# One-hots split over three engines, and a bank opened by one column, in a graph network's message stage

### Which function is being tuned?

```python
we = weight[src] * exp_e                       # one number for each edge
sum_w_exp = segment_sum(we, dst, N)
a = we / sum_w_exp[dst]
z = einsum('ed,hdk->ehk', hihj, Wg) + bg       # [E, 128]
z = silu(bn(z, g_gamma, g_beta))
msg = (a[:, :, None] * z).reshape(E, -1)
h = segment_sum(msg, dst, N)                   # the message stage
out = bn(h, n_gamma, n_beta) + x
```

### What was edited?

The bank is opened by a product of one column, at column 387 of the bank, in place of one of columns 0 to 386. VectorE builds 6 one-hots of a half in place of 7, POOL 8 in place of 9, and ScalarE the last 2: |node - iota|, then relu(1 - that) over both, then a copy scaled by the weight, with a wait on its own semaphore after each of the three steps. They are built behind the SiLU of the next half but one, and PE waits for them ahead of its fifteenth product.

```diff
--- before.py
+++ after.py
@@ -1418,6 +1418,9 @@
 
 
 
+        BY_SCALAR = 2
+        places_flat = small[:].rearrange("p k w -> p (k w)")[:, 0:BY_SCALAR * P]
+        places = places_flat.rearrange("p (u k) -> p u k", k=P)
         s_v, s_root, s_wide, s_silu, s_exp, s_sums = (sem(n) for n in ("bn_steps", "bn_root", "bn_wide", "bn_silu", "bn_exp", "bn_sums"))
         mean, var, scale_r, shift_r = (rows[:, k, :] for k in (RT0, RT1, RT2, RT3))
         z_stats = bank[5]
@@ -1477,15 +1480,16 @@
 
 
         s_z = [sem(f"msg_z{h}") for h in range(2)]
-        s_scaled, s_bn, s_msg, s_pool_onehot, s_read = (sem(n) for n in (
-            "msg_scaled", "msg_bn", "msg_ready", "msg_pool_onehot", "msg_group_read"))
+        s_scaled, s_bn, s_msg, s_pool_onehot, s_read, s_act_onehot = (sem(n) for n in (
+            "msg_scaled", "msg_bn", "msg_ready", "msg_pool_onehot", "msg_group_read", "msg_act_onehot"))
         no = 5
         items0 = no * NI
         z_in = work_flat[:].rearrange("p (h u f) -> p h u f", h=2, f=F)
 
         msg = [b[:, h * HALF:(h + 1) * HALF, :] for b in (ring, zbuf[:].rearrange("p h u f -> p (h u) f")) for h in range(2)]
         MSGS = len(msg)
-        BY_VECTOR = 7
+        BY_VECTOR = 6
+        FROM_SCALAR = HALF - BY_SCALAR
         GW = M_GROUP * SCW
         z_scale, z_shift = bank[7][:, 0:F], bank[7][:, SCW:SCW + F]
         group_sums, all_sums = psum[:, 0:M_BANKS, 0:GW], psum[:, :, 0:GW]
@@ -1511,7 +1515,7 @@
                 for q in range(HALVES):
                     if q >= 2:
                         pool.wait_ge(s_prod, items0 + (q - 1) * HALF)
-                    for u in range(BY_VECTOR, HALF):
+                    for u in range(BY_VECTOR, FROM_SCALAR):
                         last = build(nc.gpsimd, q, u)
                     last.then_inc(s_pool_onehot, 1)
 
@@ -1551,8 +1555,27 @@
                     m = msg[q % MSGS][:, :, 0:F]
                     nc.scalar.activation(m, m, ACT.Silu).then_inc(s_msg, 1)
 
+                def one_hots(q):
+                    if q >= 2:
+                        act.wait_ge(s_prod, items0 + (q - 1) * HALF)
+                    for k in range(BY_SCALAR):
+                        col = q * HALF + FROM_SCALAR + k
+                        last = nc.scalar.activation(places[:, k, :], iota_col[:], ACT.Abs, bias=dl_tab[:, col:col + 1], scale=-1.0)
+                    last.then_inc(s_act_onehot, 1)
+                    act.wait_ge(s_act_onehot, 3 * q + 1)
+                    nc.scalar.activation(places_flat, places_flat, ACT.Relu, bias=ones[:, 0:1], scale=-1.0).then_inc(s_act_onehot, 1)
+                    act.wait_ge(s_act_onehot, 3 * q + 2)
+                    for k in range(BY_SCALAR):
+                        col = q * HALF + FROM_SCALAR + k
+                        last = nc.scalar.activation(onehot[:, q % 2 * HALF + FROM_SCALAR + k, :], places[:, k, :], ACT.Copy,
+                                                    scale=weight_tab[:, col:col + 1])
+                    last.then_inc(s_act_onehot, 1)
+                    act.wait_ge(s_act_onehot, 3 * q + 3)
+
                 silu(0)
+                one_hots(0)
                 silu(1)
+                one_hots(1)
                 done = 2
                 for c in range(M_STEPS):
                     if c % 6 == 0:
@@ -1563,8 +1586,11 @@
                     held = all_sums[:, bass.ds(steps[c % 6] // 8 % 8, 1), :].rearrange("p o (k f) -> p (o k) f", f=SCW)
                     sums = acc[:, bass.ds(steps[c % 6] // 64 * M_GROUP, M_GROUP), 0:SCW]
                     nc.scalar.copy(sums, held).then_inc(s_read, 1)
-                    if done < HALVES and M_GROUP * (c + 1) >= (done - 2) * HALF + HALF // 2:
-                        silu(done)
+                    if done <= HALVES and M_GROUP * (c + 1) >= (done - 2) * HALF + HALF // 2:
+                        if done < HALVES:
+                            silu(done)
+                        if done > 2:
+                            one_hots(done - 1)
                         done += 1
                 act.wait_ge(s_prod, items0 + NI)
                 act.wait_ge(s_read, M_STEPS)
@@ -1583,13 +1609,15 @@
                         n = q * HALF + u
                         if u == BY_VECTOR:
                             pe.wait_ge(s_pool_onehot, q + 1)
+                        if u == FROM_SCALAR:
+                            pe.wait_ge(s_act_onehot, 3 * q + 3)
                         if n % M_GROUP == 0 and n // M_GROUP >= M_LAG:
                             c = n // M_GROUP - M_LAG
                             if c % 6 == 0:
                                 steps = step_values(pe, c)
                             pe.wait_ge(s_read, c + 1)
-                            to_clear = all_sums[:, bass.ds(steps[c % 6] % 8, 1), :].rearrange("p o f -> p (o f)")
-                            nc.tensor.matmul(to_clear, zeros16[:, 0:P], zeros16[:, 0:GW], start=True, stop=True, skip_group_check=True)
+                            to_clear = psum[:, bass.ds(steps[c % 6] % 8, 1), GW:GW + 1].rearrange("p o f -> p (o f)")
+                            nc.tensor.matmul(to_clear, zeros16[:, 0:P], zeros16[:, 0:1], start=True, stop=True, skip_group_check=True)
                         nc.tensor.matmul(dyn(sums_at, at[u], SCW), onehot[:, q % 2 * HALF + u, :], msg[q % MSGS][:, u, 0:SCW],
                                          start=False, stop=False, skip_group_check=True).then_inc(s_prod, 1)
 
```

### What did one profiled run look like?

How to read it: one execution, slowest core, us unless ns; L and a number is a source line. 1 busy time by engine, 2 the same in 40 slices (tenths; PEclk the granted TensorE clock), 3 DMA queues, 4 the chain that set the end, 5 groups by cost and what they waited for, 6 DMA issues and landing times. The chain is left out here.

```text
span 12997.9 us, 100211 instructions
## 1 busy us (share of the span) xinstructions
PE 5901.4 (45%) x26093; PEld 5054.1 (39%) x26093; DVE 4002.1 (31%) x11841; ACT 1131.3 (9%) x2002; POOL 8537.5 (66%) x9018
## 2 busy tenths in 40 slices
PE   1666666743333333333333433333353333334798
PEld 1566666732222323232223322223352333333566
DVE  3111111111111112111111311122145566656787
ACT  2000000000000001000000200000020010101454
POOL 5666666556666666666666566666656666666797
PEclk5555555565555556555555555555575555555787
DMA  3111111111111111111111111111124444444343
GB/s 88 45 46 46 46 46 46 37 53 46 47 47 47 46 46 52 46 47 47 47 47 46 48 47 47 47 46 47 47 58 130 136 136 138 139 137 142 123 140 115
DMA packets 600922, 904.94 MB, mean 70 GB/s; under 512 B 150787, under 2 KB 443643, under 8 KB 573771
## 3 DMA queue, kind: packets, MB, share of 16 engines
q0 software_dynamic: 254048, 522.40, 15.7%
q10 hardware_dynamic: 247712, 225.10, 5.3%
q1 hardware_dynamic: 98667, 151.31, 3.5%
HBM read 749.71 MB, written 150.14 MB: 69 GB/s over the span
## 5 line engine op out<-in xcount | busy, mean ns | idle before, releaser
L420 POOL DMA_INDIRECT rows_buf<-table,tile_cols x6252 | 5940.4, 950 | 3046.6 <-issue 1826.7
L557 PE MATMUL psum<-rows_buf,onehot 128*128 x13312 | 3641.4, 393 | 4763.8 <-issue 4553.1
L557 PEld LDWEIGHTS psum<-rows_buf,onehot 128*128 128x128 f32 x13312 | 2880.8, 281 | 5155.4 <-issue 5149.9
L504 DVE TENSOR_SCALAR onehot<-iota_col,dl_tab 128x128 f32<-128x128 f32 x4992 | 1025.1, 296 | 5716.0 <-PE psum L557 2319.7
L420 POOL DMA_INDIRECT rows_buf<-ptable,tile_cols x1563 | 1520.6, 973 | 832.2 <-issue 466.7
L1388 PE MATMUL psum<-acc,onehot 128*128 x3328 | 893.2, 437 | 1474.6 <-issue 855.2
L1388 PEld LDWEIGHTS psum<-acc,onehot 128*128 128x128 f32 x3328 | 729.9, 309 | 1637.7 <-issue 1627.3
L559 PEld LDWEIGHTS psum<-ew_tab,onehot 128*128 128x128 f32 x3328 | 914.5, 328 | 381.8 <-issue 381.1
L504 DVE TENSOR_SCALAR onehot<-iota_col,dl_tab,ew_tab 128x128 f32<-128x128 f32 x1664 | 437.4, 361 | 1797.2 <-PE psum L557 1313.0
L559 PE MATMUL psum<-ew_tab,onehot 128*128 128x1 f32 x3328 | 709.3, 275 | 368.2 <-issue 366.4
L1498 POOL TENSOR_SCALAR onehot<-iota_col,dl_tab,tile_cols 128x128 f32<-128x128 f32 x936 | 745.1, 811 | 132.4 <-PE psum L1593 68.5
(11 more groups left out here) (280 smaller groups left out, 2607.9 us busy)
## 6 DMA issues: line engine op xcount, KB each, us to landing
work<-dl_rows ACTq DMA_DIRECT2D x104, 1024.0 KB
zrows<-rows_buf ACTq DMA_DIRECT2D x104, 1024.0 KB
work<-zrows SPq DMA_DIRECT2D x104, 1024.0 KB, 4.9
rows_buf<-table,tile_cols POOLq DMA_INDIRECT x6252
rows_buf<-ptable,tile_cols POOLq DMA_INDIRECT x1563
table<-acc SPq DMA_DIRECT2D x42, 448.0 KB, 3.0
ptable<-rows_buf SPq DMA_DIRECT2D x14, 455.0 KB, 4.1
table<-work SPq DMA_DIRECT2D x14, 448.0 KB, 3.0
```

Of the source, the lines that this page charges most:

```text
L420: pool.indirect_dma_start(out=slots[:, t % (groups * GT), 0:width], out_offset=None, in_=tab, in_offset=bass.IndirectOffsetOnAxis(ap=idx_t ...
L504: last = nc.vector.tensor_scalar(onehot[:, q % 2 * HALF + u, :], iota_col[:], dl_tab[:, col:col + 1], ew_tab[:, col:col + 1] if weighted e ...
L557: last = nc.tensor.matmul(held, m, rows_t, start=False, stop=False, skip_group_check=True)
```

### What were the times without the change?

| what | number |
|---|---|
| time, median of 3 runs | 13069.25 us (13067.17 to 13069.59) |
| the profiled execution | 12999.72 us, its span 12997.9 us |
| products of the message stage, start of the first and of the last | 12126.6 us and 12927.9 us |
| window of 825 us around that stage: PE busy | 773.5 us |
| the same, VectorE | 666.7 us |
| the same, ScalarE | 449.1 us |
| the same, POOL | 731.2 us |
| granted TensorE clock in slices of 25 us of it | from 0.50 to 1.00 |

### Faster or slower?

Run time went up by 1.0%.

The kernel with the change takes 13213.89 us (13200.03 to 13215.92, 4 runs), beside 13069.42 us before (13067.17 to 13104.8, 4 runs): the ratio is 1.0102, with a 95% interval of 1.0083 to 1.012. It is slower by 144 us.

What follows compares the result with a forecast made beforehand. ScalarE was to bound the message stage: 6.2 + 2.7 = 8.9 us a half, 104 times 926 us, plus some 15 us makes 940 in place of 802, about 135 us slower: 13205 us, between 13140 and 13270.

Steps and rivals of the forecast that it cites:

- the step that carried the forecast: Message stage, ScalarE: it only seems to have room; its serial copies start 0.9 us apart though one takes 0.48 us.
- The first term: ScalarE in the message stage before the change: 554 serial copies and 104 SiLUs, some 645 us, 6.2 us a half.
- The second: ScalarE's new one-hots: close to 2.0 us of instructions plus pauses of 0.15, 0.15 and 0.4 us, 2.7 us a half.
- PE and ScalarE catching each other's pauses: Message stage, through the five groups of lag: some 15 us on top of 926 us, making 940 us.
- What PE and POOL gained: Message stage: PE falls from 10.8 to about 9.1 us a half at low clock, POOL from 7.3 to 6.5 us.
- its difference of about 135 us: Message stage: 940 us in place of 802, so the kernel about 135 us slower.
- What would have made the change faster: ScalarE's five short instructions overlap, adding only 1 us; stage at 7.2 us a half, near 13015 us; chance of faster 0.05.

### Why was the prediction right?

**The main cause: ScalarE's serial work became the bound of the message stage.** The change makes the kernel 144 us slower (13069.42 to 13213.89 us). With the one-column opening alone the message stage of 1664 products, 104 halves of 16, took 740.4 us; with the new split of the one-hots alone 966.8 us; with both 912.1 us; and 774.8 and 801.3 us in two profiles without either. When ScalarE still built its two one-hots but no product read or awaited them, the stage stayed at 911.6 us, so it isn't a late arrival but the length of ScalarE's work. When it didn't build them either, the stage fell to 659.3 us, at POOL's pace. Nor is it the clock: over the same 400 us the granted clock was 0.84 with the change, and 0.85 and 0.90 in the two profiles without it.

**ScalarE had little room before, though it was busy for only 449 of 825 us.** This was the step that carried the forecast, and it held. Each copy out of a bank waits for the one before: 0.48 us of work, a start every 0.9 us. The forecast took 6.2 us a half for SiLU and 5.33 copies, and 2.7 us for the one-hots. The first term nearly holds: the trace after has the same 0.9 us. The second was somewhat large. From the end of SiLU's slot to the next copy it is 2.32 us: two Abs in 0.68 us, because the second begins before the first has ended, the same for the two scaled copies, 0.51 us for the Relu, pauses between the steps of 0.03 to 0.04 us where 0.15 was put down, which no row had shown, and 0.37 us before the next copy. Without the one-hots the stage is bound by POOL, so the 252.3 us between the two runs put their price at 2.43 us a half at least.

The Trainium skill, page "ScalarE: Activation LUTs", section "What ACT_TABLE_LOAD costs", gives an ACTIVATE of N columns whose bias is a pointer operand, one number for each partition, as about 280 ns + 0.833 N ns, with an overlap of about 93 ns from one to the next. The trace agrees nearly: the estimate by it is 387 ns for 128 columns, beside the measured 389 for Abs, and 493 ns for 256 columns, beside 509 for Relu. The same page, section "Table sets: the hidden batching unit", says that relu, copy and abs are in every table set. The trace agrees: the only table load of the stage, of 1.28 us, comes ahead of its first SiLU, as before.

**The stage: 940 us forecast, 912 us measured.** A half takes 8.77 us, where 8.9 were put down, and the forecast added some 15 us for PE and ScalarE catching each other's pauses. The trace has next to nothing of these: of the 448 distances from one copy to the next, 371 are 0.9 us and 69 are 1.2 us. What it has is ScalarE's own reading of addresses, for six copies at a time, which the forecast left out. Ahead of every sixth copy it makes the distance 1.16 in place of 0.91 us behind another copy (69 times), and 1.88 in place of 1.07 us behind the one-hots (23 times), where SiLU used to hide it:

```profile
12588.66 0.70 ACT L1570 ACTIVATE onehot<-small,tile_cols 128x128 f32<-128x128 f32 x2
12590.55 0.48 ACT L1588 COPY acc<-psum  x1 [1.19 <-issue]
```

That is an estimated 36 us (69 x 0.25 + 23 x 0.81). SiLU starts 0.38 us behind the copy ahead of it, where the forecast had 0.9 - 0.42 = 0.48 us, which takes 10 us off. Together with 104 x (6.2 + 2.32) = 886 us that makes 912 us, all of it on ScalarE. PE waited 198.3 us for copies out of a bank, in 116 waits, beside 22.7 us before.

**What PE and POOL gained was real, and hardly counted.** Three products and their opening take 1.70 us at the low clock (12603.14 to 12604.84 us) in place of 2.02, as forecast. At 9.07 us a half that is level with ScalarE, so the opening takes 966.8 - 912.1 = 55 us off the split's cost. VectorE's and POOL's smaller shares buy nothing while ScalarE is the bound: POOL's waits for PE grew from 68.5 to 257.0 us. POOL's pace was mis-sized too, since its one-hots start 0.79 us apart and last 0.81: 6.3 us a half, and 7.1 before, where the forecast had 6.5 and 7.3.

**Two errors nearly cancelled, which was luck.** The forecast added its difference of about 135 us in the stage to the median time, with 801 us from a single profile as the old length of the stage. A second profile has 774.8 us, at a granted clock of 0.90 and not 0.85 over the same 400 us. The stage thus grew by 111 or 137 us, by which of the two it is held against. The 801 us were rather long: on the chip of four of the experiments the time outside the stage was 12208.5 to 12215.0 us in all four profiles, which leaves an estimated 780 us of the kernel before's median of 12993.5 us there, and a growth of some 130 us. So the base was some 20 us too long and the result 28 us too long. That the time came out within 9 us (13205 forecast, 13213.89 measured) is owed in part to this. How long the stage was in the executions of 13069 us stays open, as none of them was profiled. The forecast also called the products 3328 where they are 1664, each of two instructions; its 7.70 us for a half before the change are not touched by that.

**What would have made the change faster** was, by the forecast, that ScalarE's new instructions overlap and add only 1 us a half. They added over twice that.

### What carries over to other kernels?

Before work is moved to an engine that looks idle, read its timeline and not its busy share: an engine whose instructions wait for their own predecessor is full at half the busy time, and here a start every 0.9 us for 0.48 us of work took ScalarE's half from 4.3 us of busy time to 6.2 us, beside 7.1 us for POOL: it left 1 us a half and not 3. Price the moved work by the distance from the start of the instruction ahead to the start of the next useful one, self-waits included; a self-wait that guards a buffer belongs just ahead of its next use; moving it there, ahead of the next half's Abs and no longer ahead of the next copy, took 57.6 us off the stage by itself. Try the parts of a change by themselves: the one-column opening alone makes the kernel faster, 0.9962 of its time (0.9951 to 0.9973), and both parts together slower.

### What did the runs show of the hardware that was not expected?

- POOL's instructions overlap in the trace: the mean duration of a one-hot is 0.81 us (809 ns), and they start 0.79 us apart (504 in 400 us) where POOL never waits.
- Pauses on ScalarE at a wait on its own semaphore differ much with what follows. Between the steps of the one-hots they are 0.03 to 0.04 us. Ahead of a copy out of a bank, whose addresses are computed in registers by two instructions of 0.14 us (median) each, they are 0.37 to 0.43 us. Where ScalarE first reads the addresses of six copies from a table, it stood idle for 0.68 us behind a copy and for 1.19 us behind the one-hots.
- The granted clock changed with the kernel. Over the same 400 us it was 0.85 and 0.90 in two profiles of the kernel before, 0.84 after the change, 0.97 with the one-column opening alone, 1.00 with ScalarE's one-hots left out, and 0.68 with the split alone. In the kernel after the change, PE stood idle for 3.81 us before 12601.40 us, and then ran at the low level (1.2 GHz), with three products in 1.65 us. By 12609.55 us, after 0.86 us idle, it ran at the high one (2.4 GHz), with three in 0.93 us:

```profile
12601.40 0.18 PE L1620 MATMUL psum<-zero_row 1*128 1x1 bf16 x1 [3.81 <-ACT acc L1588]
...
12601.56 1.65 PE L1621 MATMUL psum<-rows_buf,onehot 128*128 128x129 f32 x6
...
12609.55 0.17 PE L1620 MATMUL psum<-zero_row 1*128 1x1 bf16 x1 [0.86 <-ACT acc L1588]
...
12609.70 0.93 PE L1621 MATMUL psum<-rows_buf,onehot 128*128 128x129 f32 x6
```

Why the clock came out as it did in each run was not tried, and how much of the split's cost without the one-column opening is the clock's stays open.
